# One-hots of the low source bits made once for a round and kept for both halves of the source blocks

**Profile.** How to read it: one execution, slowest core, us unless ns; L and a number is a source line. 1 busy time by engine, 2 the same in 40 slices (tenths; PEclk the granted TensorE clock), 3 DMA queues, 4 the chain that set the end, 5 groups by cost and what they waited for, 6 DMA issues and landing times. The chain is left out here.

```text
span 7333.7 us, 154628 instructions
## 1 busy us (share of the span) xinstructions
PE 6510.7 (89%) x40083; PEld 4724.5 (64%) x40083; DVE 5247.4 (72%) x20986; ACT 2411.5 (33%) x4536; POOL 4849.5 (66%) x4885
## 2 busy tenths in 40 slices
PE   2899999999998689999999999999999999998755
PEld 2566666666665366666777777777777777777633
DVE  7788888888887755555666667766676666776687
ACT  2555555555554422121111111211111111210154
POOL 3777777777775157777777777777777777773000
PEclk5899999999998666667898989998998988998887
DMA  4444444444444422223555445554554454555511
GB/s 141 145 135 120 134 122 133 131 125 135 120 135 120 148 88 81 80 81 106 143 146 143 140 141 144 149 147 134 143 144 143 135 149 141 144 146 185 171 56 37
DMA packets 557740, 946.02 MB, mean 129 GB/s; under 512 B 152813, under 2 KB 351722, under 8 KB 556938
## 3 DMA queue, kind: packets, MB, share of 16 engines
q1 hardware_dynamic: 378154, 574.21, 28.5%
q0 software_dynamic: 179296, 369.11, 16.1%
HBM read 576.33 MB, written 359.99 MB: 128 GB/s over the span
## 5 line engine op out<-in xcount | busy, mean ns | idle before, releaser
L1917 POOL DMA_INDIRECT sorted_rows<-p_out,p_sidx x3128 | 3125.4, 999 | 976.6 <-issue 934.4
L1173 POOL DMA_INDIRECT wgot<-y_parts,widx x1650 | 1600.7, 970 | 540.0 <-issue 513.8
L1255 PE MATMUL wdense_ps<-yb,wcounts 128*128 128x384 bf16 x8036 | 1651.9, 326 | 0.9 <-issue 0.9
L1400 ACT CAST wcounts<-wcounts_ps 128x686 bf16<-128x686 f32 x1476 | 1246.9, 845 | 895.6 <-PE wcounts_ps L1209 872.8
L1969 PE MATMUL p_back_ps<-p_back_hot,p_back 128*128 128x128 f32 x8000 | 1099.1, 296 | 36.2 <-DVE p_back_hot L2079 34.6
L2044 DVE TENSOR_SCALAR p_hot<-p_ends_ps,p_wbase 128x512 f32<-128x512 f32 x782 | 585.1, 748 | 737.3 <-PE p_ends_ps L1945 709.5
L1255 PEld LDWEIGHTS wdense_ps<-yb,wcounts 128*128 128x128 bf16 x8036 | 786.3, 98 | 458.2 <-issue 2.0
L1969 PEld LDWEIGHTS p_back_ps<-p_back_hot,p_back 128*128 128x128 f32 x8000 | 1008.8, 205 | 99.7 <-DVE p_back_hot L2079 45.6
L1953 PE MATMUL p_filt_ps<-p_wg,p_attr 64*128 64x128 f32 x6256 | 1058.2, 318 | 0.0
L1962 PE MATMUL p_values_ps<-p_window,p_hot 128*128 128x128 f32 x6256 | 1023.8, 315 | 0.0
L1953 PEld LDWEIGHTS p_filt_ps<-p_wg,p_attr 64*128 64x128 f32 x6256 | 889.6, 216 | 199.5 <-issue 197.9
(11 more groups left out here) (238 smaller groups left out, 5991.0 us busy)
## 6 DMA issues: line engine op xcount, KB each, us to landing
p_back<-sorted_rows SPq DMA_DIRECT2D x500, 516.0 KB
p_attr<-in_attr_t SPq DMA_DIRECT2D x782, 128.0 KB
sorted_rows<-zeros SPq DMA_DIRECT2D x39, 2515.5 KB
sorted_rows<-p_out,p_sidx POOLq DMA_INDIRECT x3128
wgot<-y_parts,widx POOLq DMA_INDIRECT x1650
p_rows<-rows_tab SPq DMA_DIRECT2D x782, 2.0 KB
y_parts<-yb SPq DMA_DIRECT2D x7, 1344.0 KB, 5.7
p_window_in<-v_tab SPq DMA_DIRECT2D x131, 64.0 KB
```

Source lines behind the costliest of these rows:

```text
L1173: pool.indirect_dma_start(out=got[:, par, t, :], out_offset=None, in_=y_parts, in_offset=bass.IndirectOffsetOnAxis(ap=idx[:, par, t:t + 1] ...
L1255: m = pe.matmul(sums_ps[:, par, 0:3 * P], counts[:, at, :], yb[:, at, :, :].rearrange("p n f -> p (n f)"), start=at == 0, stop=at == 2 * Y ...
L1400: act.copy(counts[:, half * YH:(half + 1) * YH, 2 * j * SPAN:(2 * j + 2) * SPAN].rearrange("p b (t d) -> p t b d", d=SPAN), counts_ps[:, b ...
L1917: pool.indirect_dma_start(out=sorted_rows, out_offset=bass.IndirectOffsetOnAxis(ap=sidx[:, g, k:k + 1], axis=0), in_=rows[:, g, k, :], in_ ...
```

**Timings so far.**

| | before |
|---|---|
| median of 3 runs | 7333.51 us (7331.99 to 7339.17) |
| profiled execution: time, span | 7335.46 us, 7333.7 us |
| TensorE matmul busy | 6510.7 us (89%) |
| VectorE busy | 5247.4 us (72%) |
| GpSimd busy | 4849.5 us (66%) |
| ScalarE busy | 2411.5 us (33%) |
| one-hots of the low bits, L1293 | 2952 instructions, 792.0 us |
| one-hots of the key, L1295 | 2952 instructions, 982.0 us |
| count matmuls, L1209 | 2952, first start at 193.7 us, last at 2320.0 us |

**Computes.**

```python
deg = segment_sum(ones_like(src), dst, num_segments=n)
deg_inv_sqrt = where(deg > 0, deg ** (-0.5), 0)
norm = deg_inv_sqrt[src] * deg_inv_sqrt[dst]
out = segment_sum(norm[:, None] * x[src], dst, num_segments=n)
x = layernorm(x + relu(out))
# second layer: softplus, linear layers, a gated sum over the same edges
x = layernorm(x + L1_gnn_ref(x, edge_attr_64, edge_index, ...))
```

**Modification.** The buffer of the low one-hots grows from 3 pairs to all 18 tiles of a round. VectorE fills it when it makes the one-hots for the first half (`half == 0`), and the counts of both halves read it. The key one-hots are made for each half as before.

```diff
-            low_hot = sb("wlow_hot", [P, HOTS, 2, P], BF16)
+            low_hot = sb("wlow_hot", [P, DT, P], BF16)
...
-                            m = pe.matmul(counts_ps[:, bank * 2 + t, 0:KEYS], low_hot[:, j % HOTS, t, :],
+                            m = pe.matmul(counts_ps[:, bank * 2 + t, 0:KEYS], low_hot[:, 2 * j + t, :],
                                           key_hot[:, j % HOTS, t, :], start=True, stop=True)
...
-                                dve.tensor_scalar(low_hot[:, j % HOTS, t, :], iota_b[:, :], cols[:, par, 0, col:col + 1],
-                                                  None, ALU.is_equal)
+                                if half == 0:
+
+                                    dve.tensor_scalar(low_hot[:, col, :], iota_b[:, :], cols[:, par, 0, col:col + 1],
+                                                      None, ALU.is_equal)
```

**After the run.** New time over old: 0.9962, so close to no change.

The changed kernel takes 7302.27 us (median of 6 runs, 7301.12 to 7308.16) beside 7332.75 us for the kernel before (6 runs, 7327.7 to 7339.17). The ratio is 0.9962, with a 95% interval of 0.9951 to 0.9972. In a later comparison the ratio was 0.9955 (0.9939 to 0.9972).

A forecast was written before the change was run, and what follows sets the result against it. The prediction took TensorE to bound the node-sum stage, so removed VectorE work would mostly become waiting and only 3 to 6 us would go: 7333.5 minus about 4 gives 7329.5 us, with 8 chances in 10 for 7319 to 7339 us.

The forecast's parts named there:

- TensorE sets the pace: Node-sum stage: TensorE bounds it, busy 398.09 of 400 us at clock 1.00, against VectorE's 330.02 us.
- The path gets only what TensorE now waits for VectorE: 5.9 us ... and 0.2 us: Node-sum stage, 400 to 2300 us: waits for count and window one-hots; half to all may go, 3 to 6 us.
- The prediction's own sum: Mid node-sum stage: dense, window and count matmuls stream about 895,000 columns, 373 us at 2.4 GHz, plus few float32 matmuls.
- the few float32 matmuls: Mid node-sum stage: said to add to the 373 us of TensorE streaming, with no size given.
- a gain to near 7315 us: Node-sum stage: needs TensorE held in ways waits don't show, such as slower weight reads; 0.09 for faster by over 0.2%.
- VectorE falls from 82% to 64% busy, and nearly all of that turns into waiting: Node-sum stage: about 75 us in 400 of VectorE work removed, nearly all becoming waits for TensorE to free a buffer.
- the start of the stage would not get shorter: Node-sum stage's pipeline filling, clock 0.50: first round's one-hots still made in full, first wait for loaded columns stays.
- The feared damage to weight loads by the larger buffer or the denser writes: VectorE's writes disturb TensorE's weight loads or later stages' clock, ending near 7350 us; 0.04 for slower by over 0.2%.
- the failed term: Node-sum stage: gain limited to TensorE's shown waits for VectorE, 5.9 and 0.2 us, of which 3 to 6 us go.

**Why the prediction was wrong.**

**The main cause.** The kernel took 7302.27 us, against 7332.75 us before and a forecast of 7329.5 us. The stage ended 33.3 us earlier for two reasons of about equal size. Both lie on VectorE, which had too little slack in the kernel before. First, its loop of 288 instructions lay so that about five packets of its own instructions were fetched again in each turn; VectorE paused 2.2 us behind the branch (79.9 us in 36 pauses), and TensorE ran out of one-hots 5 to 12.5 us later. Moving the loop by 40 memsets, with no work taken away, cut the instruction packets from 250 to 61 and a turn from 51.65 to 51.24 us; moving it by 256 brought them back and 51.63 us. Second, 36 fewer one-hots a turn let VectorE stay ahead: with the fetches gone in both, a turn fell from 51.24 to 50.78 us, 0.21 us of it when these one-hots were made one column wide and 0.25 us when they were left out.

**"TensorE sets the pace" was right in rank, but not all of the way.** At 398.09 of 400 us busy, TensorE seemed full. The trace shows a dense matmul as 326 ns long, while the next one starts after 162 ns, so up to about 160 ns of lateness vanish under the bar of the matmul ahead. From 400 to 2200 us its starts were late by 34.0 us in all, and 4.8 us after the change.

**The step that failed: "The path gets only what TensorE now waits for VectorE: 5.9 us ... and 0.2 us".** This term, of which 3 to 6 us were to go, was taken from the idle time of the matmuls. What went measured about 33 us. The weight loads of the same count matmuls, for which the one-hots have to be there, waited 61.7 us in 163 waits, against 9.9 us in 41 after the change. The prediction's own sum had room for this: it found 373 us of streaming in a 400 us stretch and let "the few float32 matmuls" stand for the rest, unpriced (they are 14 us). With the measured distances of starts (1521 dense at 162 ns, 312 window at 163, 558 count at 148 on average, 124 float32 at 111) the work is 394 us, and 6.4 us in 400 were missing, at that rate 34 us over 2,130 us. The prediction did name a gain to near 7315 us, if TensorE were held in ways that the waits don't show, but by slower weight reads, and with a chance of 0.09 for all gains over 0.2%. A hold that those waits didn't show is what there was; the weight loads themselves were no slower, 98 ns before and after for those of the dense and the count matmuls.

**"VectorE falls from 82% to 64% busy, and nearly all of that turns into waiting" was half right.** It fell to 72% (286.30 of 400 us), since neighbouring operations overlap: after a one-hot shown as 268 ns long the next operation starts 162 ns later (median). VectorE's waits for TensorE did grow, from 166 to 372 us between 400 and 2200 us. But its average said nothing of the moment that counts, just after the pause.

**Not seen at all: the change also takes 36 instructions out of the loop.** Their number and place mattered as much as their work. The pause stood in the rows of the kernel before, as 18.5 us of "issue" ahead of the one-hots in 400 us, and the prediction gave it no term.

**That the start of the stage would not get shorter held.** The first 27 us were nearly the same (8.25 us of TensorE work against 7.82, clock 0.50 in both, first count matmul at 193.4 us against 193.7), and the rest of the kernel lasted 5000.2 us against 5001.2. The feared damage to weight loads by the larger buffer or the denser writes didn't come: in the changed kernel the late starts are down to 4.8 us. The forecast range, 7319 to 7339 us, missed because it was built on the failed term.

**A note in the Trainium skill bears on the pause.** "Runtime: NRT & Kernel Launch", section on instruction fetch mechanics, says that most engines hold 512 instructions, in two blocks of 256 (TensorE more), and that a taken branch to a target outside of these two has to fetch it first. This case agrees: a loop of 288 instructions was fetched anew in each turn (250 packets), not after a move by 40 instructions (61), and again after a move by 256 (252). An estimate by that rule: a loop of 288 lies in three blocks from 31 of the 256 places where it can start in a block and in two from the others, and one of 252 never in more than two, so that the change would end the fetches wherever the loop lay. That it was three blocks here was not seen directly, only the packets and the period were.

**What to carry to other kernels.**

The pace of a pipelined engine is read from the distance of its starts and the number of instructions in a stretch, not from its busy share, and the waits of the weight loads are asked for beside those of the matmuls. An "issue" wait that comes back at every turn of a loop, with instruction packets in every turn, was a fetch here: try the loop some tens of instructions further on (40 here) before its work is thinned out. Where an engine has little lead, its instructions count beside their width: here narrowing 36 of them gave 0.21 us a turn, and leaving them out altogether 0.25 us more.

**What the runs showed of the hardware.**

- The same program with 40 more instructions on VectorE was faster: 7319.31 against 7337.76 us, ratio 0.9968 (0.9955 to 0.9981). The pause behind the branch was 2.2 us on average, 2.7 us at most.
- From the end of VectorE's loop branch to its next register operation: 3.57, 3.62 and 3.65 us on average in the three kernels with 250 to 252 instruction packets, 0.21 to 0.23 us in the four with 59 to 61.
- After an operation of VectorE on one column the next one started 123 ns later (median), after one on 128 columns 162 ns later. Both were shown longer, 205 and 268 ns on average.
- A read of a register by VectorE took 296 to 300 ns in the median, but the one about 10 us behind the branch took 1.05 us (after) and 1.11 us (before with 40 memsets) on average over the turns. What makes it long was not tried.
